# Two decoder layers with a mixture of experts on one core: routing in two groups with cards and gathered rows, and streams whose head and body run in one piece

## What was changed

Streams A, C0 and L run head and body in one piece within a pass; only C1's head stays ahead. C1 stores its normalised rows in token order and keeps the router's logits. Routing is done twice, for sequences 0 to 11 within passes 16 and 17 (`ROUTE`) and for 12 to 15 in the last pass: each pair of token and expert gets a card (token number, gate) that an indirect DMA scatters to its sorted place. The cards of a tile are loaded by SyncE, and GpSimd gathers the tile's rows by them. The loops of GpSimd over the tiles are written out. 40 tiles are sure now, 10 are in the last pass.

```diff
-N_SURE = ((2 * (B - 1) * S - E * (P - 1)) // P) // 2 * 2
+GROUPS = ((0, B - 4), (B - 4, B))
+N_SURE = ((2 * GROUPS[0][1] * S - E * (P - 1)) // P) // 2 * 2
-N_DRAIN = 8
-N_EARLY = 8
+N_DRAIN = 10
+WHOLE = ("A", "C0", "L")
...
+        def whole(lane, n):
+            yield from lane(n, True)
+            yield from lane(n, False)
...
             for name, turn in zip(STREAMS, "abcd"):
-                for head in (False, True):
-                    n = it - LAG[name] + 1 if head else it - LAG[name]
-                    if not isinstance(it, int) or 0 <= n < B:
-                        programs[turn.upper() if head else turn] = stages[name](n, head)
+                n = it - LAG[name]
+                if not isinstance(it, int) or 0 <= n < B:
+                    programs[turn] = whole(stages[name], n) if name in WHOLE else stages[name](n, False)
+                if name not in WHOLE and (not isinstance(it, int) or 0 <= n + 1 < B):
+                    programs[turn.upper()] = stages[name](n + 1, True)
...
+            def load_cards(i):
+                lo, n = ((0, N_SURE), (N_SURE, N_LATE))[i]
+                with sp.Fori(lo, lo + n) as j:
+                    row = sp.value_load(plan[0:1, 1, bass.ds(j, 1)], min_val=0, max_val=E * CAP)
+                    sp.dma_start(cards[:, bass.ds(j, 1)].rearrange("p o c -> p (o c)"), cards_dram[bass.ds(row, P), :]) \
+                      .then_inc(cards_in[i], 16)
...
-                        for e in range(2):
-                            for tile in range(TB):
-                                pool.indirect_dma_start(
-                                    hs_dram[:, :], bass.IndirectOffsetOnAxis(ap=t["posi"][:, e, tile:tile + 1], axis=0),
-                                    t["h6"][:, tile, :], None).then_inc(s["sorted"], 16)
-                        yield
...
+            def gather(j, q):
+                if j < N_SURE:
+                    pool.wait_ge(cards_in[0], 16 * N_SURE)
+                else:
+                    pool.wait_ge(cards_in[1], 16 * N_LATE)
+                if j >= 2:
+                    pool.wait_ge(hT_ps, j - 1)
+                rows = GROUPS[0][1] * S if j < N_SURE else B * S + P
+                pool.indirect_dma_start(hin[:, q], None, rows_dram[0:rows, :],
+                                        bass.IndirectOffsetOnAxis(ap=cards[:, j, 0:1], axis=0)).then_inc(h_in[q], 16)
             def scatter(j, q):
-                pool.wait_ge(to_sb, j + 1)
                 pool.wait_ge(e_y_sb, j + 1)
-                if not isinstance(j, int) or j >= 1:
+                if j >= 1:
                     pool.wait_ge(added, 16 * j)
                     pool.wait_ge(ticked, j)
                 pool.tensor_tensor(ticks[:, q:q + 1], table("row"), table("row"), ALU.add).then_inc(ticked, 1)
...
+            def scatter_cards(i):
+                n = N_CARDS[i] // 2
+                pool.wait_ge(placed, i + 1)
+                for tile in range(n):
+                    for k in range(2):
+                        pool.indirect_dma_start(cards_dram[:, :], bass.IndirectOffsetOnAxis(ap=card_at[:, k, tile:tile + 1], axis=0),
+                                                card[:, tile, k, :], None).then_inc(carded, 16)
+                    yield
...
-            with pool.Fori(0, (NJ - 1 - N_DRAIN) // 2) as i:
-                scatter(2 * i + N_DRAIN, 0)
-                scatter(2 * i + N_DRAIN + 1, 1)
-            scatter(NJ - 1, 0)
+            for j in range(N_DRAIN, NJ):
+                if j + 2 < NJ:
+                    gather(j + 2, j % 2)
+                scatter(j, j % 2)
...
-            def load(j, q):
-                row = act.value_load(plan[0:1, 1, bass.ds(j, 1)], min_val=0, max_val=E * CAP)
-                act.dma_start(hin[:, q], hs_dram[bass.ds(row, P), :]).then_inc(h_in[q], 16)
...
-    "Pool": "bdddbccbadbdDBCA",
+    "Pool": "dbcadbdbccbadbD",
-    "TensorE": "dbabdccdbadbdcbdadbadbadbcdcadbcdbdbdbcbbcddaccadccabbDDBCBA",
+    "TensorE": "bdbdacbcbdcdbaabdbacdbadbdbcacabdcbdbcdbdbcdbdccacadcdbabDD",
```

More of the change, by code:

```diff
@@ L147, in mega_kernel @@
         cv_dram = nc.dram_tensor("values_of_context", [2, B * SC, D], F32).ap()
[L148 removed]
+        rows_dram = nc.dram_tensor("rows", [B * S + P, D], F32).ap()
+        cards_dram = nc.dram_tensor("sorted_cards", [E * CAP + P, 2], I32).ap()
         tab = sb("tab", [P, TAB_W])
@@ L201, in build_layers @@
         tA, tC0, tL, tC1 = (T[n] for n in STREAMS)
-        tC1["h6"] = sb("h6_C1", [P, TB, ROW])
-        tC1["posi"] = sb("posi_C1", [P, 2, TB], I32)
+        tC1["h6"] = sb("h6_C1", [P, TB, D])
+        logits = sb("logits", [P, B, TB * E])
+        NT = TB * max(hi - lo for lo, hi in GROUPS)
+        rk, hot0, hot1, chosen, place_a = (sb(n, [P, NT, E]) for n in ("rk", "hot0", "hot1", "chosen", "place"))
+        best = sb("best", [P, 3, NT])
+        card = sb("card", [P, NT, 2, 2], I32)
+        card_at = sb("card_at", [P, 2, NT], I32)
+        cards = sb("cards", [P, NJ, 2], I32)
         tC0["x_in"], tL["x_in"], tC1["x_in"] = tA["x_out"], tC0["x_out"], tL["x_out"]
@@ L233, in build_layers @@
         e8 = at_home("e8", [P, 8, E])
[L234 to L237, removed]
+        hin = at_home("hin", [P, 2, D])
+        hT = at_home("hT", [P, 2, KD, P])
+        th = at_home("th", [P, 2, FF])
+        inner = at_home("inner", [P, 2, FF])
+        y = at_home("y", [P, 2, D])
+        innerT = at_home("innerT", [P, 2, NC, P])
+        ticks = at_home("ticks", [P, 2])
+        pads = sb("pads", [P, 2], I32)
+        gate = cards[:, :, 1].bitcast(F32)
         gu = ps[:, 0:4].rearrange("p (q g) n -> p q g n", g=2)
@@ L253, in build_layers @@
         e_y_ps, e_y_sb = sem("e_y_ps"), sem("e_y_sb")
-        mine_done, gate_sb = sem("mine_done"), sem("gate_sb")
-        to_sb = sem("to_sb")
+        route_step, route_shift, route_exp, route_ps = (sem(n) for n in ("route_step", "route_shift", "route_exp", "route_ps"))
+        gates, placed = sem("gates"), sem("placed")
+        carded = sem("carded")
+        cards_in = [sem(f"cards_in{i}") for i in range(2)]
         ticked = sem("ticked")
@@ L258, in build_layers @@
         out_stored = sem("out_stored")
-        PLAN_SURE, PLAN_LATE = 18, 18
-        PAD_ROWS = 3 * P
-        N_PADS = 2
+        PLAN_SURE, PLAN_LATE = 17, 18
+        N_PADS = 3
+        N_CARDS = [2 * TB * (hi - lo) for lo, hi in GROUPS]
         LAST = B - 1 + max(LAG.values())
@@ L325, in run @@
                 programs["x"] = context
+            if isinstance(it, int) and it in ROUTE:
+                programs["r"] = route
             if isinstance(it, int) and it == LAST:
@@ L348, in iterate @@
                     between[it]()
-                run(eng, engine, stages, it, context, tiles, late)
+                run(eng, engine, stages, it, context, route, tiles, late)
         programs = ctx.enter_context(ExitStack())
@@ L438, in lane @@
                         yield
+                        after(sp, t, "norm", n, 2)
+                        sp.dma_start(rows_dram[bass.ds(n * S, S), :].rearrange("(t p) c -> p t c", p=P), t["h6"][:, :, :]) \
+                          .then_inc(t["sem"]["rows_out"], 16)
+                        yield
                 return lane
@@ L467, in other_weights, with last_cards @@
                     load_weights(e)
[L468 to L475, removed]
                 for e in range(E // 2, E):
                     announce(e)
+            def last_cards():
+                sp.wait_ge(pads_ready, N_PADS)
+                sp.wait_ge(carded, 16 * sum(N_CARDS))
+                for e in range(E + 1):
+                    row = E * CAP if e == E else sp.value_load(row_now[0:1, e:e + 1], min_val=0, max_val=E * CAP)
+                    sp.dma_start(cards_dram[bass.ds(row, P), :], pads[:, :]).then_inc(padded, 16)
+                sp.wait_ge(plan_step, PLAN_SURE + PLAN_LATE)
+                sp.wait_ge(padded, 16 * (E + 1))
+                load_cards(1)
             def none():
@@ L604, in scatter @@
                 pool.tensor_tensor(ticks[:, q:q + 1], table("row"), table("row"), ALU.add).then_inc(ticked, 1)
-                rows = (B - 1) * S if isinstance(j, int) and j < N_DRAIN else B * S + P
-                pool.indirect_dma_start(acc_dram[0:rows, :], bass.IndirectOffsetOnAxis(ap=to[:, q:q + 1], axis=0),
+                rows = GROUPS[0][1] * S if j < N_SURE else B * S + P
+                pool.indirect_dma_start(acc_dram[0:rows, :], bass.IndirectOffsetOnAxis(ap=cards[:, j, 0:1], axis=0),
@@ L612, in tiles, with route, late @@
+            def route():
+                yield from scatter_cards(0)
+            def late():
+                pool.wait_ge(cards_in[0], 16 * N_SURE)
+                yield from scatter_cards(1)
+            def tiles():
+                after(pool, tC1, "rows_out", GROUPS[0][1], 0)
+                gather(0, 0)
+                yield
+                gather(1, 1)
+                yield
```

(194 more changed lines are left out.)

166 lines of the change are left out of this document (32 added, 134 removed).

## What the kernel has to compute

```python
x = x + _L0_attn_ref(_layernorm(x, axis=-1), ...)     # windowed attention
x = x + _L0_xattn_ref(_layernorm(x, axis=-1), ctx_1024, ctx_1024, ...)
x = x + _L0_ffn_ref(_layernorm(x, axis=-1), ...)      # ternary weights
x = x + _L1_attn_ref(_layernorm(x, axis=-1), ...)     # linear attention
x = x + _L1_xattn_ref(_layernorm(x, axis=-1), ctx_1024, ctx_1024, ...)
x = x + _L1_ffn_ref(_layernorm(x, axis=-1), ...)

def _L1_ffn_ref(x, router_w, w13, w2):
    logits = jnp.einsum('bsh,eh->bse', x, router_w)
    probs = jax.nn.softmax(logits, axis=-1)
    weights, indices = jax.lax.top_k(probs, K)                    # K = 2 of E = 8
    weights = weights / (weights.sum(axis=-1, keepdims=True) + 1e-06)
    h13 = jnp.einsum('bsh,ehi->bsei', x, w13)
    gate, up = jnp.split(h13, 2, axis=-1)
    h = jax.nn.silu(gate) * up
    y = jnp.einsum('bsei,eih->bseh', h, w2)
    y_sel = jnp.take_along_axis(y, indices[..., None], axis=2)
    return (y_sel * weights[..., None]).sum(axis=2)
```

## The kernel as it stood

| what | us |
|---|---|
| median of 3 runs | 1881.69 |
| the profiled execution's own time | 1880.68 |
| its span | 1878.8 |
| PE / DVE / ACT / POOL busy | 1627.8 / 1016.7 / 771.9 / 548.2 |
| PE busy and granted clock in 400 to 1200 us (ten passes) | 717.4 of 800, 0.95 |
| the same in 1300 to 1350 | 38.3 of 50, 0.64 |
| the same in 1350 to 1400 | 31.5 of 50, 0.67 |
| the same in 1500 to 1800 (51 tiles) | 296.5 of 300, 1.00 |

### Profiler output for the unedited kernel

How to read it: one execution, slowest core, us unless ns; L and a number is a source line. 1 busy time by engine, 2 the same in 40 slices (tenths; PEclk the granted TensorE clock), 3 DMA queues, 4 the chain that set the end, 5 groups by cost and what they waited for, 6 DMA issues and landing times. The chain is left out here.

```text
span 1878.8 us, 32851 instructions
## 1 busy us (share of the span) xinstructions
PE 1627.8 (87%) x9842; PEld 1237.3 (66%) x9843; DVE 1016.7 (54%) x2911; ACT 771.9 (41%) x1786; POOL 548.2 (29%) x839
## 2 busy tenths in 40 slices
PE   3778898988989989889898898987869999999995
PEld 3656676866768768677686776855545556665563
DVE  1145576766767667685676866755354333333331
ACT  2334364463644636446265363533313233333331
POOL 2012224133242332422424324232112322222222
PEclk9878898999989999999899998988669999999998
DMA  5310111111101111011111111130061222222224
GB/s 172 81 34 17 20 22 23 27 31 29 22 21 29 27 29 22 21 40 16 29 22 26 35 15 30 26 147 21 8 224 35 51 42 45 44 43 42 45 45 109
DMA packets 201768, 82.96 MB, mean 44 GB/s; under 512 B 158212, under 2 KB 196596, under 8 KB 199924
## 3 DMA queue, kind: packets, MB, share of 16 engines
q1 hardware_dynamic: 173248, 49.96, 11.7%
q0 software_dynamic: 13296, 17.83, 5.5%
q10 hardware_dynamic: 15172, 14.50, 2.7%
HBM read 47.64 MB, written 38.80 MB: 46 GB/s over the span
## 5 line engine op out<-in xcount | busy, mean ns | idle before, releaser
L1239 PE MATMUL ps<-w_experts,hT 128*128 x568 | 263.4, 606 | 5.3 <-issue 2.6
L561 POOL TENSOR_TENSOR s_C<-s_C,small_C 128x616 f32<-128x616 f32 x64 | 84.7, 1324 | 413.1 <-DVE small_C L1438 413.1
L1239 PEld LDWEIGHTS ps<-w_experts,hT 128*128 128x128 f32 x568 | 103.2, 192 | 115.5 <-issue 115.3
L1710 DVE SCALAR_TENSOR_TENSOR th<-th,ps 128x512 f32<-128x512 f32 x71 | 48.8, 688 | 208.0 <-ACT th L839 208.0
L1036 PEld LDWEIGHTS ps<-vmain_C,pT_C 128*128 128x128 f32 x1024 | 132.8, 198 | 26.5 <-ACT pT_C L721 16.0
L1036 PE MATMUL ps<-vmain_C,pT_C 128*128 128x34 f32 x1024 | 136.3, 279 | 11.6 <-ACT pT_C L721 11.5
L1260 PE MATMUL ps<-w_experts,innerT 128*128 x568 | 136.1, 383 | 1.3 <-ACT innerT L853 0.8
L713 ACT ACTIVATE s_C<-s_C 128x512 f32<-128x512 f32 x128 | 80.9, 632 | 112.7 <-DVE s_C L1442 49.9
L606 POOL DMA_INDIRECT sum_scratch<-y,to x71 | 110.5, 1556 | 35.7 <-issue 35.7
L1260 PEld LDWEIGHTS ps<-w_experts,innerT 128*128 128x128 f32 x568 | 103.5, 192 | 13.6 <-issue 2.2
L1433 DVE TENSOR_TENSOR s_C<-ps,tab 128x616 f32<-128x616 f32 x32 | 25.6, 800 | 157.9 <-PE ps L1021 156.4
(11 more groups left out here) (270 smaller groups left out, 3749.7 us busy)
## 6 DMA issues: line engine op xcount, KB each, us to landing
hin<-sorted_rows ACTq DMA_DIRECT2D x71, 130.0 KB, 2.1
w_experts<-in_w SPq DMA_DIRECT2D x8, 1024.0 KB, 10.5
vw_A<-v_scratch SPq DMA_DIRECT2D x256, 22.0 KB, 1.8
w<-in_proj SPq DMA_DIRECT2D x4, 1024.0 KB, 8.6
x_A<-in_x SPq DMA_DIRECT2D x16, 256.0 KB, 3.0
v_scratch<-v_A SPq DMA_DIRECT2D x16, 256.0 KB, 2.2
kbd_C<-keys_of_context SPq DMA_DIRECT2D x256, 9.6 KB, 1.6
sum_scratch<-x_out_C SPq DMA_DIRECT2D x16, 256.0 KB, 2.2
```

The costliest lines, as they stand in the source:

```text
L561: pool.tensor_tensor(t["s"][:, u % 2], t["s"][:, u % 2], mx.unsqueeze(2).broadcast_to([P, HH, SC]), ALU.subtract).then_inc(s["shift_p"], 1)
L1239: last = pe.matmul(gu[:, q, g], hT[:, q, k], w13(e, k, g), start=(k == 0), stop=(k == KD - 1))
L1710: dve.scalar_tensor_tensor(th[:, q], th[:, q], 1.0, gu[:, q, 0], ALU.add, ALU.mult).then_inc(gated_done, 1)
```

## Timing with the edit

New time over old: 1.210, so slower.

| | us |
|---|---|
| before, median of 4 runs | 1880.26 (1878.01 to 1882.23) |
| after, median of 4 runs | 2272.42 (2270.44 to 2283.63) |
| ratio after to before | 1.210 (95% interval 1.206 to 1.214) |
| span of the profiled execution, before / after | 1878.8 / 2268.6 |

What follows compares the result with a forecast made beforehand. TensorE bounds before; after, TensorE waits in a loop over each tile's gather, 9.8 us against 5.9. 1882 + 238 for 61 tiles - 26 for the passes = 2094, rounded to 2090 us, range 1960 to 2200.

Steps and rivals of the forecast that it cites:

- The loop over the gather: Expert tiles outside the last pass: gather behind scatter closes a loop, 9.8 us against 5.9, 238 us lost in 61 tiles.
- transposes and down product: First term of the tile loop, on TensorE: 2.1 us.
- y and the hand-over to the scatter: Terms of the tile loop: y 0.6 us, then 0.95 us to the scatter's issue.
- the scatter's issue: Term of the tile loop, on GpSimd: 1.56 us.
- the gather 3.8: Last term of the tile loop: 3.8 us if it lands like the scatter; a microsecond sooner, the loop is 8.
- The clock: Tile loop: TensorE's idle time costs clock, slowing the down product, up to 2 us more in the loop.
- The last pass: Its tiles can start at once, but ten at the loop's pace fill what that frees: nothing counted.
- The passes: Part of the 4.4 us a pass and routing links given back: about 2 us in 13 passes, 26 us.
- The wait I named: In the passes, a head's first transposes on TensorE wait for normalised rows: 4.4 us a pass, partly given back.

## Looking back

### Why the direction was right and the size was not

The main cause of the slowdown is the place of the gather in GpSimd's program. For each expert tile the rows of a later tile are fetched by an indirect gather that stands behind the accumulating scatter of an earlier tile's result, so the result must be finished before the next rows can be asked for. That closes a loop over TensorE, ScalarE, GpSimd and the DMA, of 10.3 us a tile where TensorE's work is 6.0 us. With only the gather issued one tile earlier, on the same two buffers, the kernel took 2032.7 us instead of 2272.4, and the tiles 6.02 us each. This much was forecast. The forecast for the kernel was 2090 us with a range of 1960 to 2200, and two steps of it failed: it counted nothing for the last pass, which lost 62.8 us, and a gain of 26 us for the passes, which lost 67.5 us. The loop alone, with nothing lost elsewhere, would have stayed inside the range (1880 and 258 are 2138 us).

1. **The loop over the gather.** I forecast it from the trace of before: the result y of a tile is written at 1601.21 us, its scatter's issue ends at 1604.19, and TensorE wants the new rows at 1604.16. That was right. I put the loop at 9.8 us and the loss at 238 us in 61 tiles; it was 10.23 us in the tile shown, and 257.8 us over 60 tiles. The terms, as forecast and as measured: transposes and down product 2.1, 4.3; y and the hand-over to the scatter 1.55, 1.1 (the trace of before shows 1.42 from the start of y to the scatter); the scatter's issue 1.56, 1.60; the gather 3.8, but it came 0.3 us after the scatter and landed in 2.8. So the gather was sized too long, since I took the time of the accumulating scatter for it, and the clock too short: I gave the low clock 0.8 us on top of 9.0, and the down product alone took 1.6 us more. That the sum came within 0.5 us of the measured loop is in part luck, as these errors go against each other.
2. **The clock.** I said that the idle time would cost clock, and it did: 2.0 us of idle at each tile, then the down product in 3.45 us at a granted clock of 0.57. With the idle time gone it took 1.89 us, and the granted clock over the tiles was 1.00.
3. **The last pass.** This step failed. I counted nothing for it, on the ground that its tiles could start at once and would fill what that frees at the loop's pace. They could not start at once: tile 0 came 69.1 us into the pass, against 24.5 before, and that is 44.7 of the 62.8 us lost; the other 18.1 lie in the ten tiles behind it. TensorE stood still for 57.0 us on the way to tile 0. GpSimd gathers a tile's rows by cards (a card holds a row's token number and gate), and SyncE has to load these first. I had not asked how long 40 such loads in a row take, nor what stands behind the wait for them. They took 58.2 us, 1.46 us each. GpSimd waited for all 40 ahead of its first gather, and behind that gather in its program stood its work on the scores of the last sequence's cross attention, for which ScalarE and then TensorE waited. With the first 12 cards loaded apart the hole shrank from 57.0 to 15.8 us and the kernel took 2240.0 us. The Trainium skill has the rule for such a wait in "PSUM — Partial Sum Buffer", section Engine vs sequencer instructions: the queues of ScalarE, VectorE and GpSimd are strictly first in, first out. The trace agrees: GpSimd's step on these scores starts at 1513.39 us, as soon as the gather ahead of it is through (1512.29 us, 1.08 us long), and before that gather GpSimd had been idle for 62.67 us.
4. **The passes.** I forecast a gain of 26 us from the shorter wait for normalised rows and the routing work that goes. This step failed too: they lost 67.5 us instead. The wait I named shrank only from 4.4 to 3.7 us a pass. And stream A's head (the norm and the projections at the start of its work on a sequence) now runs in the pass that needs it, so its input is loaded in that pass too, and SyncE issued this load behind the context loads of another stream. VectorE stood there 11.5 us a pass, and TensorE 4.7 us for VectorE. With that load moved ahead alone the kernel took 2171.2 us, and a pass 73.9 us, against 76.0 before the change and 80.4 after it. TensorE's granted clock went with it: in 400 to 1200 us it was 0.95 before the change, 0.89 after it and 0.93 with the load moved ahead. So a gain of the size I named was there, 2.1 us a pass, and a new wait took it away and 4.5 us more. That it came from the wait I named is not shown: with the load moved ahead this wait was 3.7 us a pass as well, 0.7 less than before the change. I had looked for what the change takes out of TensorE's waits and not at what SyncE's new order puts first.
5. **The sum.** Of the 390 us by which the spans differ, 258 lie in the tiles, where I forecast 238, and 130 in the two stages where I expected a small gain or nothing. With the earlier gather, the first cards apart and A's load ahead together the kernel took 1885.6 us, 0.6% over the kernel of before measured beside it. That is a balance and not the old course: the passes then end 36.3 us earlier than before the change, and the first twelve tiles take 124.0 us against 88.6. Those that run in the last pass still have the gather behind the scatter, and why this stretch is longer was not tested further.

The change adds 48 card scatters on GpSimd ahead of the last pass and 16 in it. That the 48 cost little is only read, not tested: from the last residual of stream A to the last pass's projection, the stretch that holds them, it is 149.1 us before and 149.7 after. What the 16 cost is open.

### What to carry to other kernels

An engine that runs in order fetches only as early as the instruction ahead of it allows: if a fetch for a later tile stands behind the store of an earlier one, draw the loop from the store's source to the fetch's user, and issue the fetch one tile earlier if the buffer is free by then. The same holds for a wait for a whole batch of loads placed ahead of other streams' work: wait for the first few. And when the start of a stream's work is moved into the pass that uses it, its input's load should be issued before loads that nobody needs yet.

### What the runs showed of the hardware

- An indirect gather of 128 rows of 1 KB kept GpSimd 1.00 us and landed 2.8 us after its start; the accumulating indirect scatter of the same size kept it 1.60 us and landed in 3.8. The prediction had taken the second figure for the first.
- 40 loads of 1 KB from a loop of SyncE, each with its row read from a table first, came 1.46 us apart, while one of these instructions itself lasts 0.35 us. They moved 1 GB/s in that stretch, and with 12 instead of 40 ahead of it the first gather waited 21.18 us instead of 62.67.
- With 2.0 us of idle time at each tile of 10.2 us the granted clock was 0.83 to 0.84 over 500 us. The down product that followed the idle time ran near the 1.2 GHz level (granted clock 0.57), the gate and up products behind it (3.60 us for eight) at 2.4 GHz (1.00). With the idle time gone the clock over 100 us of tiles was 1.00.
